# A two-layer recurrence with an expert mixture behind it: second layer five steps behind the first, first block at step 10, weight splits at steps 8 to 27

## The chip, the cores and the metric

The kernel runs on 1 core of one Trainium2 chip. The metric is the device time in microseconds of one execution; a change is judged by the median of several executions of the kernel before and of the kernel after. Engines are named as in the profile: PE is TensorE (PEld its weight loads), DVE is VectorE, ACT is ScalarE, POOL is GpSimd, SP is SyncE.

## What is computed

The input `x` is 32 sequences of 32 steps of 128 features, all in float32. Four layers follow, each added to its input:

```
x = x + rnn(x, h0=cond, Wx0, Wh0, b0)      # h[t] = tanh(x[t] @ Wx + b + h[t-1] @ Wh)
x = x + rnn(x, h0=cond, Wx1, Wh1, b1)      # the same form, with its own weights
x = x + moe(x, cond)                       # gate over 4 experts (top 2) and a shared expert
x = x + demod(x, cond, weight)             # ((x * ys) @ weight) * d
```

In the expert layer each expert is `gelu(x @ w1 + b1) @ w2 + b2` with 512 hidden features. A gate takes the means of `x` over the whole sequence and two parts of it. Expert 1 is left out in the middle third of the steps and expert 2 in the first third. The fourth layer scales each output column by `d`, an inverse square root worked out from `cond` and the weight.

## The kernel before, in words

Everything lies transposed, with features on the partitions and (step, batch) on the free axis, so that one step is 32 columns. One loop over `s` from 0 to `ALL_STEPS`, written out on each engine in its own order, sets the order of all work. Every engine takes its instructions strictly in that order, and semaphores join them.

**The two recurrences.** In step `s` PE does the recurrent product of the first layer for `t = s` (`recurrent_one`, line 724) and that of the second layer for `t = s - LAG` (`recurrent_two`, line 736). ACT adds the bias and takes the tanh of each (lines 320 and 324). Each recurrent product adds to an input product that was put in PSUM before it for a group of 4 steps: `input_one(g)` (line 701, from the transposed tokens `xT`) and `input_two(g)` (line 713, from `x1T`, the first layer's output). `WX0_STEP` and `WX1_STEP` say in which step an input product is issued ahead of its group; a group not listed there is issued right before the first recurrent product of the group. The second layer's input needs `x1T`, which DVE makes for a whole group (`x1_piece(g)`, line 446, in step `4g + 3`), and PE waits for it in front of the product:

```
                pe.wait_ge(x1_ready, g + 1)
                nc.tensor.matmul(rnn_view(1, t), wx1_sb[:], x1T[:, t * B:(t + G) * B], start=True, ...
```

**Around them.** `X_CHUNKS` says in which step tokens are transposed by PE (line 687) and copied by DVE (line 382). `WARM_STEP[s]` is the number of filler products of 512 bf16 columns (line 665) in step `s`. The list of biases (lines 844 and 614), the sums for the fourth layer (lines 851, 428, 433 and three Newton rounds of lines 438 to 440) and the gate's inputs have fixed steps.

**The expert layer.** The work is cut into 12 units (expert, range of steps) of 4 blocks of 128 hidden features, 48 blocks in all. Block `k` has its up product in step `FILL0 + 2k` (line 757, or lines 759 to 761) and its down product in step `FILL0 + 2(k + 3) + 1` (line 782, or lines 786 to 788); ACT's gelu is line 334. The first two units and the last are done in plain float32. All others are done as three products of split numbers: each operand is cut into a high and a low part. DVE makes these parts: of the weights of one expert in `split_up` and `split_down` (lines 393, 395 and 400, 402), of the second layer's output `x2T` in two halves (`x2_round`, `x2_rest`, lines 467 and 472, in steps `X2_SPLIT` and one later), and of each hidden block (lines 483, 487). `SPLIT_STEP[e]` holds the steps in which DVE does the two halves of an expert's weights, and `SPLIT_ORDER` the order in which their semaphores count.

Within one step DVE's order is: `x1_piece`, `x2_quad` (line 455, the second layer's output), token copies, bias list, inputs and sums of the fourth layer, Newton rounds, gate inputs, `x2_round` or `x2_rest`, weight splits, hidden split, shared unit.

Up to step 31 both layers run, then the second alone until step `T + LAG - 1`. After that the blocks and the gate are left, and the fourth layer at the end.

Of the kernel before, what the change touches and what calls it, by code (L numbers as in the profile page):

```python
# [13 lines left out]
SHARED = E  # L14


LAG = 6
STEPS = T + LAG
G = 4
FILL0 = LAG + 5  # L20
AHEAD = 3
# [20 lines left out]

WEIGHT_ORDER = [SHARED, 0, 3, 1, 2]

X_CHUNKS = [(0, 1, 0, None), (1, 2, 1, 1), (2, 4, 2, 3), (4, 8, 0, 4)]
SPLIT_ORDER = [SHARED, 3, 1, 0, 2]
SPLIT_STEP = {SHARED: (11, 13), 3: (17, 20), 1: (25, 27), 0: (29, 31), 2: (32, 34)}
WX0_STEP = {1: 2, 2: 6, 3: 10, 4: 14}
WX1_STEP = {0: 5, 1: 9, 2: 12}


X2_SPLIT = [LAG + 16, LAG + 32]


WARM_START, WARM_WAIT = 7, 2
WARM_STEP = [2, 2, 1, 1, 0, 1, 0, 0, 1, 0, 1, 0, 1, 0, 1, 0]
LIST_STEP, DEMOD_STEP = 8, 7
PSUM_FROM = 15
PLAIN_UNITS = 2
# [8 lines left out]
def build(nc, x, cond, wx0, wh0, b0, wx1, wh1, b1, gate_w, gate_b, time_w, time_b,  # L68
# [4 lines left out]
    with ctx:  # L73
# [70 lines left out]
        def rnn_view(layer, t):  # L144

            group = t // G
            bank = hid_ps[3] if layer == 0 and group in (1, 3) else hid_ps[2] if layer == 1 and group == 1 else rnn_ps[layer]
            return bank[:, 0:G * B].rearrange("p (s b) -> p s b", s=G)
# [38 lines left out]
        def end_step(u):  # L187
            return FILL0 + 2 * (u * NB + NB - 1 + AHEAD) + 1

        early_units = [u for u in routed_units if end_step(u) < GATE_END]  # L190
        late_units = [u for u in routed_units if end_step(u) >= GATE_END]
        weight_rank = {e: i for i, e in enumerate(SPLIT_ORDER)}

# [6 lines left out]
        def xT_chunks(t):  # L200
            return sum(1 for k0, _, _, _ in X_CHUNKS if k0 * TPT < t)

# [12 lines left out]
        def x2_at(s):  # L215
            return (s - LAG) // G if s >= LAG and (s - LAG) % G == G - 1 else None

# [93 lines left out]
        def _(act):  # L311
# [5 lines left out]
            def recurrent(s):  # L317
                if s < T:
                    act.wait_ge(pre1_ready, s + 1)
                    nc.scalar.activation(h1[:, s + 1, :], rnn_view(0, s)[:, s % G, :], ACT.Tanh, bias=rnn_bias[0]).then_inc(tanh1_done, 1)  # L320
                t = s - LAG
                if t >= 0:
# [45 lines left out]
        def _(dve):  # L368
# [10 lines left out]
            def tokens_out(c):  # L379
                k0, k1, bank, _ = X_CHUNKS[c]  # L380
                dve.wait_ge(x_ps, c + 1)
                nc.vector.tensor_copy(xT[:, k0 * P:k1 * P], hid_ps[bank][:, 0:(k1 - k0) * P]).then_inc(xT_ready, 1)
# [8 lines left out]
            def split_up(e):  # L391
                dve.wait_ge(up_in[e], 16)
                nc.vector.tensor_copy(up_hi[:, e, :], up_raw[:, e, :]).then_inc(up_top, 1)
                dve.wait_ge(up_top, weight_rank[e] + 1)
                nc.vector.tensor_tensor(up_lo[:, e, :], up_raw[:, e, :], up_hi[:, e, :].bitcast(f32),
                                        ALU.subtract).then_inc(up_ready, 1)

            def split_down(e):
                dve.wait_ge(dn_in[e], 16)
                nc.vector.tensor_copy(dn_hi[:, e, :, :], dn_raw[:, e, :, :]).then_inc(dn_top, 1)  # L400
                dve.wait_ge(dn_top, weight_rank[e] + 1)
                nc.vector.tensor_tensor(dn_lo[:, e, :, :], dn_raw[:, e, :, :], dn_hi[:, e, :, :].bitcast(f32),
                                        ALU.subtract).then_inc(dn_ready, 1)
# [46 lines left out]
            def x2_quad(q):  # L450
                t0, t1 = q * G, q * G + G
                cols = slice(t0 * B, t1 * B)
                dve.wait_ge(tanh2_done, t1)
                dve.wait_ge(x1_ready, q + 1)
                nc.vector.tensor_tensor(x2T[:, cols].rearrange("p (t b) -> p t b", b=B),
                                        x1T[:, cols].rearrange("p (t b) -> p t b", b=B),
                                        h2[:, t0 + 1:t1 + 1, :], ALU.add).then_inc(x2_sum, 1)
                for i, (a, b) in enumerate(((0, HEAD), (HEAD, WRIST), (WRIST, T))):
                    if t0 < b <= t1:
                        dve.wait_ge(x2_sum, q + 1)  # L460
                        nc.vector.tensor_reduce(sums[:, i, :], x2T[:, a * B:b * B].rearrange("p (t b) -> p b t", b=B),
                                                AX.X, ALU.add).then_inc(gate_step, 1)
# [6 lines left out]
            def x2_rest(h):  # L469
                cols = slice(h * N // 2, (h + 1) * N // 2)  # L470
                dve.wait_ge(x2_top, h + 1)
                nc.vector.tensor_tensor(x2_lo[:, cols], x2T[:, cols], x2_hi[:, cols].bitcast(f32),
                                        ALU.subtract).then_inc(x2_ready, 1)
# [129 lines left out]
            for s in range(ALL_STEPS):  # L603
                if s < STEPS:
                    if x1_at(s) is not None:
                        x1_piece(x1_at(s))
                    if x2_at(s) is not None:
                        x2_quad(x2_at(s))
                for c, (_, _, _, at) in enumerate(X_CHUNKS):
                    if s == at:  # L610
# [17 lines left out]
                for h in range(2):  # L628
                    if s == X2_SPLIT[h]:
                        x2_round(h)  # L630
                    if s == X2_SPLIT[h] + 1:
                        x2_rest(h)
                for e in SPLIT_ORDER:
                    if SPLIT_STEP[e][0] == s:
                        split_up(e)
                    if SPLIT_STEP[e][1] == s:
                        split_down(e)
# [24 lines left out]
        def _(pe):  # L662
            def keep_warm(n, into=y_ps[0]):
                for _ in range(n):
                    nc.tensor.matmul(into[:].rearrange("p (r c) -> p r c", c=P), warm_src[:],  # L665
                                     warm_src[:].rearrange("p (r c) -> p r c", r=1).broadcast_to([P, 512 // P, P]), start=True, stop=True)
# [11 lines left out]
            def tokens_in(c):  # L678
                k0, k1, bank, _ = X_CHUNKS[c]
                if c == 1:  # L680
                    pe.wait_ge(x_next_in, 16)
                if c >= 2:
                    pe.wait_ge(x_rest_in, 16 * TPT)
                if c == 3:
                    pe.wait_ge(xT_ready, 1)
                for k in range(k0, k1):
                    last = nc.tensor.transpose(hid_ps[bank][:, (k - k0) * P:(k - k0 + 1) * P], x_tok[:, k, :], ident[:])
                last.then_inc(x_ps, 1)

            def input_one(g):  # L690

                t = g * G
                if g == 0:
                    pe.wait_ge(wx0_in, 16)
                if g == 1:
                    pe.wait_ge(condT_ready, 1)
                    pe.wait_ge(h2_start, 1)
                pe.wait_ge(xT_ready, xT_chunks(t + G))
                if g >= 2:
                    pe.wait_ge(tanh1_done, t if g >= 5 else t - G)  # L700
                nc.tensor.matmul(rnn_view(0, t), wx0_sb[:], xT[:, t * B:(t + G) * B], start=True, stop=False, skip_group_check=True)  # L701

            def input_two(g):

                t = g * G
                if g == 0:
                    pe.wait_ge(wx1_in, 16)
                if g == 1:
                    pe.wait_ge(xT_ready, 3)
                if g >= 2:  # L710
                    pe.wait_ge(tanh2_done, t if g >= 3 else t - G)
                pe.wait_ge(x1_ready, g + 1)
                nc.tensor.matmul(rnn_view(1, t), wx1_sb[:], x1T[:, t * B:(t + G) * B], start=True, stop=False, skip_group_check=True)  # L713

            def recurrent_one(t):

                if t % G == 0 and t // G not in WX0_STEP:
                    input_one(t // G)
                if t == 0:
                    pe.wait_ge(wh0_in, 16)  # L720
                    pe.wait_ge(h1_start, 1)
                else:
                    pe.wait_ge(tanh1_done, t)
                nc.tensor.matmul(rnn_view(0, t)[:, t % G, :], wh0_sb[:], h1[:, t, :],  # L724
                                 start=False, stop=True, skip_group_check=True).then_inc(pre1_ready, 1)

            def recurrent_two(t):

                if t % G == 0 and t // G not in WX1_STEP:
                    input_two(t // G)  # L730
# [94 lines left out]
            for s in range(ALL_STEPS):  # L825
                if s < T:
                    recurrent_one(s)
                if LAG <= s < STEPS:
                    recurrent_two(s - LAG)
                for c, (_, _, _, at) in enumerate(X_CHUNKS):  # L830
                    if s == at:
                        tokens_in(c)
                for g, at in WX0_STEP.items():
                    if s == at:
                        input_one(g)
                for g, at in WX1_STEP.items():
                    if s == at:
                        input_two(g)
                if s < len(WARM_STEP):
                    keep_warm(WARM_STEP[s])  # L840
                if s == LIST_STEP:
# [55 lines left out]
```

## Time and profile before

| what | value |
|---|---|
| median of 3 executions | 93.45 us (93.23 to 105.02) |
| the profiled execution | 93.77 us, its span 91.9 us, granted clock 0.995 |
| PE busy | 84.8 us, 92% of the span |
| DVE busy | 62.1 us, 68% |
| ACT busy | 59.0 us, 64% |
| POOL busy | 17.0 us, 19% |

The span runs from the first to the last instruction; the profiled execution's own time is 1.87 us more than it. Busy times of PE are of pipelined matmuls whose ends are modelled, so they say which engine is full and not how well it is used. In the timeline each line has a start, a duration, an engine, a line of the kernel, the operation with its output and input, a count, and in brackets the idle time of the engine before it and what ended that. One fp32 matmul of the program shows as two passes ("x2").

### The profile page before, as it was taken

Reading aid. Unit: us, or ns where it says so; the run is one execution under the profiler, and the core shown is the slowest. Engines: PE = TensorE matmul, PEld = TensorE weight load, DVE = VectorE, ACT = ScalarE, POOL = GpSimd, SP = SyncE. Lnnn points to the kernel's source line nnn. Section 1 sums busy time; section 2 is a strip of 40 time slices with the busy share of each in tenths; the row PEclk is TensorE's granted clock in tenths of the full one; section 3 lists DMA queues with packets and bytes.
Section 4 is the critical chain, followed back from the end, with each engine's and each line's share of the span. In section 5 each row is a group of like instructions: output and inputs, shape, how many; then the busy total and the mean of one; then the engine's idle time right before and its main releaser. Section 6 shows DMA issues by size and latency. Waiting matters only on the chain.

```text
span 91.9 us, 1557 instructions
## 1 busy us (share of the span) xinstructions
PE 84.8 (92%) x494; PEld 70.5 (77%) x494; DVE 62.1 (68%) x164; ACT 59.0 (64%) x146; POOL 17.0 (19%) x30
## 2 busy tenths in 40 slices
PE   5999999999999999999799999999999999999800
PEld 1366889789999996878488898888888889999600
DVE  0022624999967999999985889674663848659820
ACT  0513466677776776555579989798988999923000
POOL 5870000000000000000000000199250233770000
PEclk9999999999999999999999999999999999999997
DMA  0585899300000000000000000000000000000221
GB/s 10 161 207 145 273 302 345 96 0 0 0 7 0 0 7 0 0 0 0 0 0 0 0 0 7 0 0 0 0 0 0 4 0 0 0 11 13 78 85 52
DMA packets 6246, 4.14 MB, mean 45 GB/s; under 512 B 515, under 2 KB 5566, under 8 KB 6238
## 3 DMA queue, kind: packets, MB, share of 16 engines
q1 hardware_dynamic: 5862, 3.82, 14.2%
q0 software_dynamic: 192, 0.14, 0.6%
q10 hardware_dynamic: 184, 0.08, 0.3%
q8 instruction: 4, 0.07, 0.3%
q14 instruction: 4, 0.03, 0.1%
HBM read 3.52 MB, written 0.52 MB: 44 GB/s over the span
## 4 chain that ended last, share of the span: by engine, by line
PE 89%; ACT 3%; DVE 1%; issue 1%; DVEq 0%
PE hid_ps L759 9%; PE y_ps L786 8%; PE hid_ps L761 8%; PE hid_ps L760 8%; PE y_ps L788 8%; PE y_ps L787 8%; PE y_ps L665 7%; PE rnn_ps L736 6%; PE rnn_ps L724 5%; PE hid_ps L757 5%; PE y_ps L782 4%; PE hid_ps L724 2%; PE rnn_ps L713 2%; ACT hid L334 2%; PE rnn_ps L701 2%; PE rnn_ps L799 1%
## 5 line engine op out<-in xcount | busy, mean ns | idle before, releaser
L487 DVE TENSOR_TENSOR hid_lo<-hid_ps,hid_hi 128x512 fp32r<-128x512 f32 (+3 forms) x29 | 17.5, 606 | 10.0 <-ACT hid_hi L339 9.5
L334 ACT ACTIVATE hid_ps<-hid_ps,bias_col 128x512 f32<-128x512 f32 (+3 forms) x29 | 17.3, 595 | 4.1 <-PE hid_ps L761 2.8
L339 ACT ACTIVATE hid_hi<-hid_ps 128x512 fp32r<-128x512 f32 (+3 forms) x29 | 15.4, 532 | 0.9
L759 PE MATMUL hid_ps<-x_hi,up_hi 128*128 128x512 f32 (+3 forms) x36 | 13.6, 378 | 0.7 <-issue 0.7
L786 PE MATMUL y_ps<-hid_hi,dn_hi 128*128 128x512 f32 (+3 forms) x36 | 13.6, 377 | 0.0
L334 ACT ACTIVATE hid<-hid_ps,bias_col 128x128 f32<-128x128 f32 (+4 forms) x19 | 9.4, 496 | 5.9 <-PE hid_ps L757 2.9
L761 PE MATMUL hid_ps<-x_hi,up_lo 128*128 128x512 f32 (+3 forms) x36 | 13.0, 360 | 0.0
L760 PE MATMUL hid_ps<-x_lo,up_hi 128*128 128x512 f32 (+3 forms) x36 | 13.0, 360 | 0.0
L787 PE MATMUL y_ps<-hid_hi,dn_lo 128*128 128x512 f32 (+3 forms) x36 | 12.9, 358 | 0.0
L788 PE MATMUL y_ps<-hid_lo,dn_hi 128*128 128x512 f32 (+3 forms) x36 | 12.9, 358 | 0.0
L320 ACT ACTIVATE h<-rnn_ps,cond_col 128x32 f32<-128x32 f32 x24 | 6.8, 285 | 7.7 <-PE rnn_ps L724 7.7
L736 PE MATMUL rnn_ps<-h,wh_sb 128*128 128x32 f32 x56 | 10.4, 268 | 0.4 <-ACT h L324 0.4
L285 POOL TENSOR_TENSOR w_ys<-w_bc,ysT 128x32 f32<-128x32 f32 x1 | 0.3, 257 | 53.1 <-DVE w_bc L656 53.1
L736 PEld LDWEIGHTS rnn_ps<-h,wh_sb 128*128 128x128 f32 x56 | 8.5, 190 | 1.5 <-ACT h L324 1.2
L724 PEld LDWEIGHTS rnn_ps<-h,wh_sb 128*128 128x128 f32 x48 | 7.6, 189 | 2.1 <-ACT h L320 1.3
L665 PE MATMUL y_ps<-warm_src 128*128 128x512 bf16 x20 | 8.1, 491 | 1.1 <-DVE warm_src L369 1.1
L324 ACT ACTIVATE h<-rnn_ps,cond_col 128x32 f32<-128x32 f32 x28 | 8.0, 286 | 1.3 <-PE rnn_ps L736 1.2
L724 PE MATMUL rnn_ps<-h,wh_sb 128*128 128x32 f32 x48 | 8.6, 261 | 0.2 <-ACT h L320 0.2
L759 PEld LDWEIGHTS hid_ps<-x_hi,up_hi 128*128 128x128 f32 x36 | 6.8, 188 | 2.0 <-issue 1.1
L280 POOL TENSOR_TENSOR mix<-mix,wy 128x512 f32<-128x512 f32 (+2 forms) x5 | 5.8, 1151 | 10.5 <-DVE wy L519 7.3
L761 PEld LDWEIGHTS hid_ps<-x_hi,up_lo 128*128 128x128 f32 x36 | 6.8, 188 | 0.9
L788 PEld LDWEIGHTS y_ps<-hid_lo,dn_hi 128*128 128x128 f32 x36 | 6.8, 188 | 0.9
(142 smaller groups left out, 145.8 us busy)
## 6 DMA issues: line engine op xcount, KB each, us to landing
up_raw<-in_L_cond_ew SPq DMA_DIRECT2D x4, 256.0 KB, 5.9
dn_raw<-in_L_cond_ew SPq DMA_DIRECT2D x4, 256.0 KB, 5.8
out<-o_sb SPq DMA_DIRECT2D x7, 64.0 KB
x_tok<-in_x SPq DMA_DIRECT2D x4, 96.0 KB, 2.9
up_raw<-in_L_cond_sw SPq DMA_DIRECT2D x1, 256.0 KB, 2.7
dn_raw<-in_L_cond_sw SPq DMA_DIRECT2D x1, 256.0 KB, 3.1
x_tok<-in_x SPq DMA_DIRECT2D x2, 64.0 KB
wh_sb<-in_L_cond_Wh SPq DMA_DIRECT2D x2, 64.0 KB, 2.9
```

Source lines behind the costliest of these rows:

```text
L334: nc.scalar.activation(gelu_out(k, n), hid_ps[k % HPS][:, 0:n], ACT.Gelu_apprx_tanh, bias=bias_col[:, e * NB + j:e * NB + j + 1]).then_inc ...
L339: nc.scalar.activation(hid_hi[:, k % HB, 0:n], gelu_out(k, n), ACT.Identity).then_inc(hid_top_act, 1)
L487: nc.vector.tensor_tensor(hid_lo[:, k % HB, 0:n], gelu_out(k, n), hid_hi[:, k % HB, 0:n].bitcast(f32), ALU.subtract).then_inc(hid_ready, 1)
L665: nc.tensor.matmul(into[:].rearrange("p (r c) -> p r c", c=P), warm_src[:], warm_src[:].rearrange("p (r c) -> p r c", r=1).broadcast_to([P ...
L724: nc.tensor.matmul(rnn_view(0, t)[:, t % G, :], wh0_sb[:], h1[:, t, :], start=False, stop=True, skip_group_check=True).then_inc(pre1_ready, 1)
L736: nc.tensor.matmul(rnn_view(1, t)[:, t % G, :], wh1_sb[:], h2[:, t, :], start=False, stop=True, skip_group_check=True).then_inc(pre2_ready, 1)
L759: nc.tensor.matmul(o, up_hi[:, e, w], x2_hi[:, c0:c0 + n], start=True, stop=False)
L760: nc.tensor.matmul(o, up_hi[:, e, w], x2_lo[:, c0:c0 + n], start=False, stop=False)
L761: nc.tensor.matmul(o, up_lo[:, e, w], x2_hi[:, c0:c0 + n], start=False, stop=True).then_inc(hid_mm, 1)
L786: nc.tensor.matmul(o, dn_hi[:, e, j, :], h_hi, start=j == 0, stop=False)
L787: nc.tensor.matmul(o, dn_lo[:, e, j, :], h_hi, start=False, stop=False)
L788: last = nc.tensor.matmul(o, dn_hi[:, e, j, :], h_lo, start=False, stop=j == NB - 1)
```

## The change

Seven tables and constants are changed, and no function. The second layer runs 5 steps behind the first in place of 6, so `FILL0`, the first block's step, is 10 in place of 11, and all steps that are worked out from these two come one earlier; the first layer's steps stay. The input products that are issued ahead come up to one step earlier (five of the seven). The last token chunk (4 transposes) goes from step 4 to step 6. The weight splits, in steps 11 to 34 before, stand in steps 8 to 27, with expert 0 second in place of fourth. Two filler products are added, in steps 7 and 13.

```diff
-LAG = 6
+LAG = 5
-X_CHUNKS = [(0, 1, 0, None), (1, 2, 1, 1), (2, 4, 2, 3), (4, 8, 0, 4)]
-SPLIT_ORDER = [SHARED, 3, 1, 0, 2]
-SPLIT_STEP = {SHARED: (11, 13), 3: (17, 20), 1: (25, 27), 0: (29, 31), 2: (32, 34)}
-WX0_STEP = {1: 2, 2: 6, 3: 10, 4: 14}
-WX1_STEP = {0: 5, 1: 9, 2: 12}
+X_CHUNKS = [(0, 1, 0, None), (1, 2, 1, 1), (2, 4, 2, 3), (4, 8, 0, 6)]
+SPLIT_ORDER = [SHARED, 0, 3, 1, 2]
+SPLIT_STEP = {SHARED: (8, 10), 0: (12, 13), 3: (15, 17), 1: (19, 21), 2: (25, 27)}
+WX0_STEP = {1: 2, 2: 5, 3: 9, 4: 13}
+WX1_STEP = {0: 4, 1: 8, 2: 12}
-WARM_STEP = [2, 2, 1, 1, 0, 1, 0, 0, 1, 0, 1, 0, 1, 0, 1, 0]
+WARM_STEP = [2, 2, 1, 1, 0, 1, 0, 1, 1, 0, 1, 0, 1, 1, 1, 0]
```

## Rows read from the trace of the kernel before

**Rows 1.** The page, part 1: busy time and share of the span by engine.

```profile
PE 84.8 (92%) x494; PEld 70.5 (77%) x494; DVE 62.1 (68%) x164; ACT 59.0 (64%) x146; POOL 17.0 (19%) x30
```

**Rows 2.** Chain of waits: start, length, engine, tile, line, count.

```profile
14.35 0.30 PE hid_ps L701 x2
14.65 0.22 PE y_ps L665
14.87 0.14 PE rnn_ps L724 x2
```

**Rows 3.** Busy time of each engine in the stretch from 15.37 to 24.07 us.

```profile
15.37:24.07 8.70, 8.55 (x67) 7.74 (x65) 8.25 (x30) 6.34 (x25) 0.00 (x0) 1.00 0.18 53
```

**Rows 4.** Timeline of DVE, steps 8 to 19.

```profile
13.14 0.28 DVE L428 TENSOR_SCALAR s_eps<-y_ps 128x128 f32<-128x128 f32 x1
...
15.37 0.29 DVE L446 TENSOR_TENSOR x1T<-xT,h 128x128 f32<-128x128 f32 x1 [1.15 <-ACT h L320]
...
16.04 0.42 DVE L393 CAST up_hi<-up_raw 128x512 fp32r<-128x512 f32 x1
...
17.10 0.22 DVE L433 TENSOR_SCALAR newton<-s_eps 128x128 int32<-128x128 int32 x1
...
17.70 0.42 DVE L400 CAST dn_hi<-dn_raw 128x512 fp32r<-128x512 f32 x1
...
18.76 0.28 DVE L438 TENSOR_TENSOR newton<-demod 128x128 f32<-128x128 f32 x1
...
19.62 0.28 DVE L446 TENSOR_TENSOR x1T<-xT,h 128x128 f32<-128x128 f32 x1
...
21.86 0.42 DVE L393 CAST up_hi<-up_raw 128x512 fp32r<-128x512 f32 x1
...
22.93 0.28 DVE L438 TENSOR_TENSOR newton<-demod 128x128 f32<-128x128 f32 x1
...
23.78 0.28 DVE L446 TENSOR_TENSOR x1T<-xT,h 128x128 f32<-128x128 f32 x1
```

**Rows 5.** Timeline of PE, step 22: the fifth input product of the second layer.

```profile
24.68 0.47 PE L713 MATMUL rnn_ps<-x1T,wx_sb 128*128 128x128 f32 x2
```

**Rows 6.** Timeline, 38 to 45 us: the end of the second layer and what follows.

```profile
38.68 0.69 ACT L334 ACTIVATE hid<-hid_ps,bias_col 128x512 f32<-128x512 f32 x1 [0.50 <-PE hid_ps L761]
...
38.85 0.42 DVE L400 CAST dn_hi<-dn_raw 128x512 fp32r<-128x512 f32 x1
...
39.92 0.42 DVE L483 CAST hid_hi<-hid 128x512 fp32r<-128x512 f32 x1
...
40.05 0.29 ACT L324 ACTIVATE h<-rnn_ps,cond_col 128x32 f32<-128x32 f32 x1 [0.50 <-PE rnn_ps L736]
...
40.98 0.28 DVE L455 TENSOR_TENSOR x2T<-x1T,h 128x128 f32<-128x128 f32 x1
...
43.80 0.68 DVE L472 TENSOR_TENSOR x_lo<-x2T,x_hi 128x512 fp32r<-128x512 f32 x1
...
44.59 0.48 PE L759 MATMUL hid_ps<-x_hi,up_hi 128*128 128x512 f32 x1 [0.67 <-issue]
```

**Rows 7.** The page, part 6: DMA of the experts' down weights, median time to landing.

```profile
dn_raw<-in_L_cond_ew SPq DMA_DIRECT2D x4, 256.0 KB, 5.8
```

**Rows 8.** Timeline: the last weight load that SP issues.

```profile
12.78 0.44 SPq L242 DMA_DIRECT2D dn_raw<-in_L_cond_ew  x1
```

**Rows 9.** Chain of waits: filler products at the start and after it.

```profile
1.06 3.17 PE y_ps L665 x7
...
6.04 0.43 PE y_ps L665 x2
```

**Rows 10.** Stretches behind the last matmul; the number after POOL's is the granted clock.

```profile
88.00:89.00 1.00, 0.00 (x0) 0.00 (x0) 0.00 (x0) 0.00 (x0) 0.00 (x0) 1.00 0.28 83
...
91.00:92.00 1.00, 0.00 (x0) 0.00 (x0) 0.00 (x0) 0.00 (x0) 0.00 (x0) 0.50 0.01 3
```

## The prediction, made before the kernel after was run

> **What bounds the kernel now.** I read the page's engine row first: PE is busy 92% of the span [rows 1]. The chain of waits, read next, runs through PE nearly everywhere up to 44 us: pieces of recurrent products (0.14), input products (0.30) and fillers (0.22) stand end to end [rows 2]. So a step of the recurrences costs what PE has to do in it, and a removed step gives back only the gaps of PE, not its work.
>
> Then I asked for stretches. Between the third and the fifth piece of `x1T` DVE is busy 8.25 of 8.70 us [rows 3]: it is as full as PE there. Its timeline shows why that matters. DVE takes its queue in order; `x1T` pieces come at 15.37, 19.62 and 23.78, and between the first and the last there is no gap [rows 4]. PE's fifth input product of the second layer starts at 24.68 [rows 5], and `x1T` for it was ready at 23.78 + 0.28 = 24.06: 0.62 us to spare. The reader should see that this small reserve joins two full engines.
>
> The last view is the end of the recurrences. The last tanh of the second layer ends at 40.05 + 0.29 = 40.34, but DVE adds it only at 40.98, and the low part of the second half of `x2T` follows at 43.80 to 44.48; PE waits 0.67 us for it, up to 44.59 [rows 6]. DVE is late there because the down weights of expert 2 are split from 38.85 on and the hidden split behind them starts at 39.92, though its gelu ended at 38.68 + 0.69 = 39.37 [rows 6].
>
> **The change part by part.** *One step less.* PE's work up to the fifth input product is the same but for one recurrent product less (0.14, or some 0.25 where its operand comes late) and two fillers more (2 x 0.22) [rows 2]. Blocks, input products and layer 2 come in the same number. With no other wait PE would reach that product 0.2 to 0.3 us later by work, less what gaps close. The gaps are small by [rows 3]: 8.70 - 8.55 = 0.15 in that stretch; I bound them by 0 and 0.9 and take 0.6, as the first ten steps hold little work. PE then is there at about 24.4.
>
> *Input products ahead, tokens later, fillers.* Their work is counted above; they only change which step holds it. The tokens moved to step 6 are needed in step 13, and their copy on DVE ends in step 7 ahead of the second `x1T` piece: hidden, with little to spare, and if not hidden it is PE's few tenths in a stretch where DVE decides (below).
>
> *Weight splits, DVE.* This is the term that decides. A half of a split (high and low part) takes 17.10 - 16.04 = 1.06 us; 18.76 - 17.70 gives the same, and 22.93 - 21.86 = 1.07 [rows 4].
>
> (a) Anchor. Before, DVE idled 1.15 us ahead of the `x1T` piece at 15.37 [rows 4]. Now both halves of the shared expert (2 x 1.06 = 2.12) stand between the sums at 13.14 and that piece. The sums follow the bias list, which PE transposes in step 8; an input product (0.30) and a filler (0.22) [rows 2] are now ahead of it, so I put them 0.45 later, at 13.6. With 0.28 for themselves the piece starts at 13.6 + 0.28 + 2.12 = 16.0 instead of 15.37. Bounds 15.6 (no delay of the list) and 16.3.
>
> (b) From the third piece to the fifth. Before: 23.78 - 15.37 = 8.41 without a gap, with three halves in it (shared up and down, expert 3 up) [rows 4]. Now four: expert 0 up and down (steps 12, 13), expert 3 up and down (15, 17). All else is the same list: gate inputs, first guess, three Newton rounds, two `x2T` pieces and a sum over steps. So 8.41 + 1.06 = 9.47, and some 0.2 for a wait on the tanh of the second layer in step 12, which is close by (0 to 0.4). The fifth piece starts at 16.0 + 9.67 = 25.7, ends at 25.98, and PE's product starts at 26.0.
>
> (c) PE, at about 24.4, so waits 1.6 us in step 21. Its queue is in order: behind the product are that step's second-layer product, the down product, and the first layer's next step, so ACT has nothing to do either. Against the row of before the product is 26.0 - 24.68 = 1.3 late. Bounds: +1.0 and +1.7. PE's own gains and fillers of the first 20 steps vanish in this wait.
>
> (d) The rest of the recurrences has the same PE work as before plus one first-layer product (0.14) and its tanh; the next `x1T` pieces (steps 23, 27, 31) come within a tenth or two of PE's need by the same sum. I take +0.1; bounds 0 and +0.5.
>
> (e) The gain at the end. In steps 29 to 34 no weights are split any more; the last split is in step 27. The hidden split behind which the last `x2T` piece stood can start with its gelu, 39.92 - 39.37 = 0.55 earlier, and the wait of 0.67 shrinks by 0.55 to about 0.1. Bounds: 0 and 0.67.
>
> *DMA.* No issue is moved. The last weight load is issued at 12.78 [rows 8] and such loads land 5.8 after issue [rows 7], so at about 18.6; the splits of experts 3, 1 and 2 come after 20. Cost nothing. POOL's queue is untouched; it waits for the gate until much later.
>
> Sum: +1.3 + 0.1 - 0.55 = +0.85 on the span of 91.9, and on the profiled execution's 93.77 it gives 94.6. The median is 0.32 below that execution, so I forecast 94.3, 0.9% slower, which is no change by the measure of 2% (about what a measurement of this kernel can tell). The ends are 1.0 + 0 - 0.67 = +0.3 and 1.7 + 0.5 - 0 = +2.2: 93.8 to 95.6.
>
> **The rivals.** *Faster, by the step.* If DVE keeps up and PE reaches step 21's product unhindered at 24.4, the terms are -0.3 + 0.1 - 0.6 = -0.8: 92.6. For it: the splits leave steps 29 to 34, where DVE was late. Against it: DVE would have to find 1.6 us in a stretch in which it idled under half a microsecond [rows 3]. It decides if the fifth `x1T` piece starts before 24.2. Chance 0.15. A gain of over 2% (1.9 us) would need every gap of PE up to 45 us to close as well: 0.04 at most.
>
> *Slower, by the clock.* While PE waits in step 21 its clock could fall from 2.4 to 1.2 GHz. The rows show both levels: seven fillers at the start took 3.17, that is 0.45 each, and two at 6.04 took 0.43 together, 0.22 each [rows 9]. The Trainium skill, "TensorE: Matmul & The Clock Gate", section "HAM oscillation — how this bites in real kernels", says that waits between bursts of matmuls let the clock fall, so that the next burst starts cold. If it fell and took as long to come back as at the start (1.06 to about 5.7, an estimate from where the fillers change length), half of 4.6 us of PE's work would be lost: +2.3 on top of +0.85, so 96.6. Against it: nothing ran on PE in 88 to 89 us, behind its last work, and the clock granted there was still 1.00; it was 0.50 only in 91 to 92 [rows 10]. It decides only if the wait is much longer than I work out. Chance 0.07.
>
> *The change doesn't do what it says*: that a split finds its weights not landed is excluded by the DMA rows, so I give it nothing of its own.
>
> **How the numbers follow.** Forecast (DVE late in step 21, partly given back at 44 us) 0.76, of which about 0.08 lies over 2% (above 95.3) at the upper ends of (c) and (d); faster by the step 0.15, of which 0.04 over 2%; clock 0.07; 0.02 elsewhere within 2%. So faster 0.04, same 0.81, slower 0.15. The range runs from 92.8, which takes in most of the second case, to 95.6, the end of the first; what lies outside is the clock and the fastest part of the second case.
>
> **What would show it.** In the profile after: DVE without a gap from the sums to the fifth `x1T` piece; that piece at about 25.7; PE idle for over 1 us ahead of the fifth input product on line 713, with DVE's line 446 as its releaser; no split of weights behind step 27, and the wait ahead of line 759 near 45 us under 0.3. I am wrong if PE goes through step 21 without that wait, if the fifth piece starts before 25, or if the wait at 45 us stays and the sum comes to over +1.5.

## The result and the profile after

The kernel after takes 95.23 us (median of 5 executions; those that were compared took 95.23, 95.03 and 94.97), the kernel before 93.38 us beside it. The ratio is 1.0174, with a 95% interval from 1.0134 to 1.0215: slower by 1.3 to 2.2%. Here and below, executions of 97.8 us and more, most of them with a mean granted clock of 0.89 or less, are left out of every ratio. The profiled execution of after took 95.23 us with a span of 93.4, against 93.77 and 91.9 before: +1.5 us of span where +0.85 was worked out. It lies in the range, and the likeliest sum was little more than half of what came.

The page of after, busy time by engine: PE does the work of [rows 1], in a longer span.

```profile
PE 84.7 (91%) x496; PEld 70.5 (75%) x496; DVE 62.4 (67%) x164; ACT 58.9 (63%) x146; POOL 17.0 (18%) x30
```

The timeline of DVE after, which answers to [rows 4]:

```profile
13.36 0.28 DVE L428 TENSOR_SCALAR s_eps<-y_ps 128x128 f32<-128x128 f32 x1
13.56 0.42 DVE L393 CAST up_hi<-up_raw 128x512 fp32r<-128x512 f32 x1
...
15.68 0.29 DVE L446 TENSOR_TENSOR x1T<-xT,h 128x128 f32<-128x128 f32 x1
...
16.69 0.29 DVE L455 TENSOR_TENSOR x2T<-x1T,h 128x128 f32<-128x128 f32 x1 [0.25 <-ACT h L324]
...
20.28 0.28 DVE L446 TENSOR_TENSOR x1T<-xT,h 128x128 f32<-128x128 f32 x1
...
23.58 0.42 DVE L400 CAST dn_hi<-dn_raw 128x512 fp32r<-128x512 f32 x1
...
25.50 0.28 DVE L446 TENSOR_TENSOR x1T<-xT,h 128x128 f32<-128x128 f32 x1
```

The reader is to see DVE go from the sums to the fifth `x1T` piece with one gap of 0.25 us, and that piece at 25.50 where it was at 23.78. PE waits for it. The timeline of all engines after, at the places of [rows 5] and [rows 6]:

```profile
25.93 0.46 PE L713 MATMUL rnn_ps<-x1T,wx_sb 128*128 128x128 f32 x2 [0.90 <-DVE x1T L446]
...
42.06 0.29 ACT L324 ACTIVATE h<-rnn_ps,cond_col 128x32 f32<-128x32 f32 x1 [0.50 <-PE rnn_ps L736]
...
42.49 0.28 DVE L455 TENSOR_TENSOR x2T<-x1T,h 128x128 f32<-128x128 f32 x1
...
45.32 0.69 DVE L472 TENSOR_TENSOR x_lo<-x2T,x_hi 128x512 fp32r<-128x512 f32 x1
...
46.11 0.47 PE L759 MATMUL hid_ps<-x_hi,up_hi 128*128 128x512 f32 x1 [0.17 <-issue]
```

Three differences make up the whole. The fifth input product starts at 25.93 instead of 24.68 [rows 5]: +1.25, of which 0.22 is there already in step 9 (13.15 against 12.93). From there to the eighth one it is +0.81, by the stretches below. From the eighth to the first product on line 759 behind the recurrences (44.59 in [rows 6]) it is -0.54. The sum is +1.52.

Stretches of PE before, cut at its fifth to eighth input product and at line 759 (length, busy time and count, granted clock, DMA share, GB/s):

```profile
24.68:28.45 3.77, 3.77 (x31) 1.00 0.01 4
28.45:32.62 4.17, 4.17 (x33) 1.00 0.00 0
32.62:36.43 3.81, 3.65 (x25) 1.00 0.02 4
36.43:44.59 8.16, 7.29 (x39) 1.00 0.00 0
```

The same stretches after:

```profile
25.93:29.98 4.05, 3.88 (x28) 1.00 0.01 4
29.98:34.43 4.45, 4.39 (x34) 1.00 0.00 0
34.43:38.49 4.06, 3.91 (x27) 1.00 0.01 4
38.49:46.11 7.62, 7.24 (x38) 1.00 0.00 0
```

The first three stretches, of four steps each, are 0.25 to 0.28 longer than before, and only a part of it is shown as idle time. They are not of one kind: the first two hold an input product of line 701 each, the third holds none. To see where the first +0.28 goes, read start against start. First the kernel before, timeline of PE and ACT, one pair of steps:

```profile
26.43 0.38 PE L701 MATMUL rnn_ps<-xT,wx_sb 128*128 128x128 f32 x2
...
26.63 0.47 ACT L334 ACTIVATE hid<-hid_ps,bias_col 128x256 f32<-128x256 f32 x1 [0.23 <-PE hid_ps L757]
...
27.00 0.28 ACT L320 ACTIVATE h<-rnn_ps,cond_col 128x32 f32<-128x32 f32 x1
27.01 0.47 PE L782 MATMUL y_ps<-hid,dn_raw 128*128 128x128 f32 x2
...
27.33 0.41 PE L724 MATMUL rnn_ps<-h,wh_sb 128*128 128x32 f32 x2
```

And the kernel after:

```profile
27.87 0.47 ACT L334 ACTIVATE hid<-hid_ps,bias_col 128x256 f32<-128x256 f32 x1 [0.23 <-PE hid_ps L757]
...
28.03 0.47 PE L782 MATMUL y_ps<-hid,dn_raw 128*128 128x128 f32 x2
28.24 0.28 ACT L320 ACTIVATE h<-rnn_ps,cond_col 128x32 f32<-128x32 f32 x1
...
28.66 0.46 PE L701 MATMUL rnn_ps<-xT,wx_sb 128*128 128x128 f32 x2 [0.17 <-ACT h L320]
```

In both kernels the first layer's tanh (line 320) stands on ACT behind the gelu of the block that came up the step before (line 334), and PE cannot go on with the first layer until it is done: the recurrent product needs its result, and in the kernel line 701, from its sixth group on, waits for all earlier tanh of the layer as well. Before, the input product of line 701 lay between the up product and the down product, so PE came to the end of the down product (0.32 from 27.01 to 27.33) just as the tanh ended. After, line 701 comes behind the down product. That step has less for PE to do, PE arrives early, and from the down product to the next start it is 0.63 us (28.03 to 28.66). The input product itself then lengthens the step of the up product, which had no wait to fill. That is theory A for the +0.81. Its rivals were the moved splits and the work itself.

The other two stretches of after, timeline of PE:

```profile
32.28 0.68 PE L782 MATMUL y_ps<-hid,dn_raw 128*128 128x256 f32 x2
33.02 0.46 PE L701 MATMUL rnn_ps<-xT,wx_sb 128*128 128x128 f32 x2
...
35.39 0.32 PE L724 MATMUL rnn_ps<-h,wh_sb 128*128 128x32 f32 x2
...
36.38 0.30 PE L724 MATMUL rnn_ps<-h,wh_sb 128*128 128x32 f32 x2
```

In the second, it is 0.74 from the down product to line 701, where before the next first-layer product came 0.52 behind the same down product (30.98 to 31.50); this is the same place, though no wait is printed there. The third is another matter. It holds two recurrent products of the first layer, where the stretch of before holds one, at 33.58. That product takes 0.14, and the other 0.11 is spread over starts that come some hundredths later. So theory A can account for 0.56 of the 0.81. Another 0.14 is work that the prediction had counted in its term (d), and no run explains the last 0.11.

### The profile page after: what moved, and what is told of

It reads as the page before. It is cut to its first block, busy times and chain, and to the rows that moved or that the text cites. A ratio compares the mean times of both kernels' runs of the same rounds, so it can differ in the third digit from the quotient of the medians.

```text
span 93.4 us, 1561 instructions
## 1 busy us (share of the span) xinstructions
PE 84.7 (91%) x496; PEld 70.5 (75%) x496; DVE 62.4 (67%) x164; ACT 58.9 (63%) x146; POOL 17.0 (18%) x30
## 4 chain that ended last, share of the span: by engine, by line
PE 75%; DVE 5%; ACT 4%; DMA 4%; SPq 3%; issue 2%; DVEq 0%; ACTq 0%
PE hid_ps L759 9%; PE y_ps L786 8%; PE hid_ps L760 8%; PE hid_ps L761 8%; PE y_ps L787 7%; PE y_ps L788 7%; PE rnn_ps L736 5%; DMA x_tok<-in_x 4%; PE hid_ps L757 4%; PE y_ps L782 3%; PE rnn_ps L724 3%; ACT hid L334 3%; PE rnn_ps L713 2%; PE y_ps L665 2%; PE hid_ps L724 2%
## 5 line engine op out<-in xcount | busy, mean ns | idle before, releaser
L736 PE MATMUL rnn_ps<-h,wh_sb 128*128 128x32 f32 x56 | 10.4, 268 | 0.4 <-ACT h L324 0.2
L724 PE MATMUL rnn_ps<-h,wh_sb 128*128 128x32 f32 x48 | 8.0, 250 | 0.3 <-ACT h L320 0.3
L786 PEld LDWEIGHTS y_ps<-hid_hi,dn_hi 128*128 128x128 f32 x36 | 6.8, 188 | 0.9
```

The lines of the kernel that those rows point to most:

```text
L736: nc.tensor.matmul(rnn_view(1, t)[:, t % G, :], wh1_sb[:], h2[:, t, :], start=False, stop=True, skip_group_check=True).then_inc(pre2_ready, 1)
L786: nc.tensor.matmul(o, dn_hi[:, e, j, :], h_hi, start=j == 0, stop=False)
```

## The experiments

**The kernel after with the old splits** (lag 5, block 0 at step 10).

```diff
-SPLIT_ORDER = [SHARED, 0, 3, 1, 2]
-SPLIT_STEP = {SHARED: (8, 10), 0: (12, 13), 3: (15, 17), 1: (19, 21), 2: (25, 27)}
+SPLIT_ORDER = [SHARED, 3, 1, 0, 2]
+SPLIT_STEP = {SHARED: (11, 13), 3: (17, 20), 1: (25, 27), 0: (29, 31), 2: (32, 34)}
```

> The kernel after with the weight splits back in the steps and order of before (steps 11 to 34); everything else as after. Theory A (two terms: DVE late in step 21 because of the early splits, and some 0.9 us lost later because the blocks one step earlier put the first layer's input products of steps 20, 24 and 28 into the steps of the up products): the wait ahead of the fifth input product on line 713 falls from 0.90 to under 0.2 and that product starts at about 24.9 instead of 25.93; the loss from there to the end of the second layer stays (+0.7 to +0.9 against before); the late wait ahead of line 759 is back at 0.5 to 0.7. Span about 92.8, 0.6 less than after. Rival B (all loss comes from DVE's splits): the later loss goes too, span 92.2 or less.

Measured: ratio 1.0196 [1.0090, 1.0302], spans 94.0 (profiled) and 93.1. Timeline of PE:

```profile
13.62 0.41 PE L724 MATMUL rnn_ps<-h,wh_sb 128*128 128x32 f32 x2
...
24.01 0.46 PE L701 MATMUL rnn_ps<-xT,wx_sb 128*128 128x128 f32 x2 [0.17 <-ACT h L320]
...
25.38 0.46 PE L713 MATMUL rnn_ps<-x1T,wx_sb 128*128 128x128 f32 x2
...
37.94 0.46 PE L713 MATMUL rnn_ps<-x1T,wx_sb 128*128 128x128 f32 x2
...
46.63 0.47 PE L759 MATMUL hid_ps<-x_hi,up_hi 128*128 128x512 f32 x1 [1.24 <-issue]
```

The wait for DVE in step 21 is gone, so the early splits made it. From the recurrent product of step 9 to the fifth input product it is 25.38 - 13.62 = 11.76; in after it was 25.93 - 13.15 = 12.78. The early splits cost 1.02 there. From the fifth to the eighth product it is 37.94 - 25.38 = 12.56, exactly as after: the +0.81 is not the splits'. And the late wait is back, at 1.24. The span missed the expected 92.8, since that wait grew and this execution's step 9 began 0.47 later than in after; the other compared execution, with 93.1, was near it.

Before, the same way from step 9 (start at 12.93) to the fifth product took 11.75. So a step less gave nothing up to there, even with DVE out of the way. (The two stretches hold nearly the same work: with lag 5 one input product less and one filler more.)

Taken together, this run says more than its parts. From step 9 to line 759 it is 46.63 - 13.62 = 33.01 here, 46.11 - 13.15 = 32.96 in after and 44.59 - 12.93 = 31.66 before. On lag 5 the new splits take 1.02 at the fifth product and give 1.07 back at the end, so in sum they move nothing, and the two compared executions are no faster than after's. What makes the kernel slower than before is there with the old splits too, 1.35 us of it, and so belongs to the lag, the block's place and the small edits beside them: 0.81 between the fifth and the eighth product, and 0.53 behind the eighth (8.69 against 8.16), where the late wait is longer.

**The new splits alone, lag 6.**

```diff
-SPLIT_ORDER = [SHARED, 3, 1, 0, 2]
-SPLIT_STEP = {SHARED: (11, 13), 3: (17, 20), 1: (25, 27), 0: (29, 31), 2: (32, 34)}
+SPLIT_ORDER = [SHARED, 0, 3, 1, 2]
+SPLIT_STEP = {SHARED: (8, 10), 0: (12, 13), 3: (15, 17), 1: (19, 21), 2: (25, 27)}
```

> The kernel before with the weight splits of after (steps 8 to 27, expert 0 second); everything else as before. Theory A: the fifth input product waits for DVE and starts at about 25.7 instead of 24.68 (+1.0); no loss between it and the end of the second layer (0 to +0.2); the late wait shrinks by 0.55. Span 92.3 to 92.5 against 91.9. Rival B (the splits cause all): the later loss of 0.9 comes as well, span 93.2 or more.

Measured: ratio 1.0054 [1.0013, 1.0094], spans 91.7 to 92.6. The spans lie about the expected 92.3 to 92.5 and under rival B's 93.2. In the profiled execution the granted clock was 0.88 in 20 to 21 us and 0.50 from there on, so the wait at the fifth product cannot be read. Without the lag and the block's place the splits move the time by half a per cent; most of the 1.7% needs the other half of the change.

**Lag 5 with block 0 at step 11**, old splits.

```diff
-FILL0 = LAG + 5
+FILL0 = LAG + 6
```

> As the first kernel of this call (lag 5, splits of before), but the first block at step 11 as before, so that up products stand in odd steps again and the input products of the first layer in steps 20, 24, 28 share their steps with down products. Theory A: the later loss of 0.7 to 0.9 is gone for the most part (0 to 0.3 left); span 0.4 to 0.9 under that of the first kernel, near 92.0. Rival C (the later loss belongs to the second layer's lag itself, its tanh and DVE pieces coming a step earlier): nothing changes against the first kernel.

Measured: ratio 1.0123 [1.0054, 1.0192], profiled span 92.6. Timeline of PE:

```profile
13.21 0.41 PE L724 MATMUL rnn_ps<-h,wh_sb 128*128 128x32 f32 x2
...
24.42 0.46 PE L713 MATMUL rnn_ps<-x1T,wx_sb 128*128 128x128 f32 x2 [0.26 <-DVE x1T L446]
...
36.76 0.49 PE L713 MATMUL rnn_ps<-x1T,wx_sb 128*128 128x128 f32 x2 [0.15 <-ACT h L324]
...
45.46 0.47 PE L759 MATMUL hid_ps<-x_hi,up_hi 128*128 128x512 f32 x1 [0.29 <-issue]
```

Step 9 to the fifth product takes 11.21, 0.54 less than before, but this is no gain: the up product of that step (0.51 from start to start) now comes behind the mark. The place to compare is line 759, with the same block everywhere: 45.46 - 13.21 = 32.25 from step 9, 0.76 less than with block 0 at step 10 and 0.59 more than before, although the gate's product now stands in front of it. So the block's place alone moves this stretch. The fifth to eighth products take 12.34, still 0.59 more than before (+0.22, +0.03 and +0.34 by stretch). With an odd lag one of the two input products always falls into the steps of the up products: line 701 with block 0 at step 10, line 713 with step 11. That fits a loss which moved to the other input product and shrank by 0.22; the lag alone, without its meeting with the up products, is not ruled out for the rest. The time stayed above the expected one.

**Lag 6 with block 0 at step 10.**

```diff
-FILL0 = LAG + 5
+FILL0 = LAG + 4
```

> The kernel before with the first block at step 10 instead of 11; lag 6, splits and all else as before. Up products then share their steps with the input products of both layers. Theory A: from the fifth input product to the end of the second layer PE loses 0.7 to 1.2 us against before (10.9 us there), span 92.3 to 93.2. Rival C: no loss there, span 91.9 or a little less, as the blocks start a step earlier.

The profiled execution's granted clock fell behind 22 us (0.64, then 0.50), and no ratio came of it; one other execution, at a clock of 0.996, took 98.14 (span 96.2). That is slower, as theory A says, but by far more than its 92.3 to 93.2, and from one execution. Up to 22 us the clock was 1.00, and PE's timeline there can be read:

```profile
15.67 0.41 PE L724 MATMUL hid_ps<-h,wh_sb 128*128 128x32 f32 x2 [0.33 <-ACT h L320]
...
17.67 0.41 PE L724 MATMUL hid_ps<-h,wh_sb 128*128 128x32 f32 x2 [0.27 <-ACT h L320]
...
20.04 0.41 PE L724 MATMUL rnn_ps<-h,wh_sb 128*128 128x32 f32 x2 [0.27 <-ACT h L320]
```

Three waits for the first layer's tanh, with the lag and the splits of before. In after there are two of them (0.33 ahead of 15.70 and 0.27 ahead of 19.77), with lag 5 and step 11 one of 0.15, as before. So the block's place makes these early waits. In after they come to 0.60 against 0.15 before; that they took what a step less would have given is likely, not shown: with block 0 at step 11, where they are gone, DVE's wait of 0.26 stands in their place.

**The gelu out of the tanh's way, in after.** The gelu and the hidden split are issued one step later, behind the next step's two tanh.

```diff
-                if slot(s)[0] is not None:
-                    gelu(slot(s)[0])
+                if slot(s - 1)[0] is not None:
+                    gelu(slot(s - 1)[0])
...
-                    hidden_split(slot(s)[0])
+                    hidden_split(slot(s - 1)[0])
```

> The kernel after, with each gelu on ACT (and the hidden split on DVE) one step later, behind the two tanh of the next step instead of ahead of them; nothing else. Theory A (after the fifth input product PE loses 0.8 us because in steps that hold only a down product the next tanh of the first layer waits on ACT behind the gelu, and the input product of steps 24 and 28 and the recurrent product behind it wait for that tanh): the gaps of 0.35 ahead of line 701 go, from the fifth to the eighth input product of layer 2 PE takes 11.8 to 12.1 us instead of 12.56; the wait in step 21 for DVE stays and grows, as PE comes earlier. Span 0.5 to 1.0 under after's. Rival C (the loss belongs to the lag, or PE has that much work): nothing changes, or it gets slower as the hidden parts come later.

Every execution took 103.7 to 106.3 us. Timeline of PE:

```profile
23.26 0.47 PE L782 MATMUL y_ps<-hid,dn_raw 128*128 128x128 f32 x2
23.67 0.46 PE L701 MATMUL rnn_ps<-xT,wx_sb 128*128 128x128 f32 x2
...
26.36 0.62 PE L713 MATMUL rnn_ps<-x1T,wx_sb 128*128 128x128 f32 x2 [1.21 <-DVE x1T L446]
```

The stretches around it, all engines (PE, PEld, DVE, ACT, POOL, then the granted clock):

```profile
25.00:26.00 1.00, 0.15 (x3) 0.04 (x1) 0.93 (x5) 0.29 (x1) 0.00 (x0) 1.00 0.00 0
26.00:27.00 1.00, 0.64 (x4) 0.67 (x5) 0.96 (x4) 0.00 (x0) 0.00 (x0) 0.77 0.03 8
27.00:28.00 1.00, 1.00 (x7) 1.00 (x6) 0.96 (x4) 0.65 (x2) 0.00 (x0) 0.50 0.00 0
```

From the down product to line 701 it is 0.41 here, without a wait; in after the same pair, 22.91 to 23.55, took 0.64 with a wait of 0.17 for the tanh. That is theory A's mechanism in one place, at full clock, by moving the gelu alone; it is still 0.09 more than the 0.32 of before. What it gained went into the wait for DVE, which grew from 0.90 to 1.21, and behind it the clock was at half: the rival of the prediction that after itself did not show. The total says nothing on A.

**The same in the kernel before**, over all steps, and up to step 36 only.

> The kernel before with the same shift of gelu and hidden split by one step. Theory A: before has few such gaps (0.3 in step 16, 0.33 and 0.37 near the end of the second layer), so it gains less than the kernel after: 0.2 to 0.8 us. Rival C: no change or slower.

Measured: ratio 1.0254 [1.0198, 1.0309], profiled span 94.1. The fifth to eighth products took 36.57 - 24.99 = 11.58 against 11.75: 0.17 gained, little, as expected with a lag of 6. The miss is the end. The late wait grew to 1.67, and line 759 came at 45.27, 0.36 later than before when counted from step 9. From there to the end it took 1.5 more than before, with a granted clock of 0.59, 0.50, 0.50 and 0.70 in the four microseconds from 47 on.

```diff
-                if slot(s)[0] is not None:
-                    gelu(slot(s)[0])
+                back = s - 1 if s <= 36 else s
+                if slot(back)[0] is not None:
+                    gelu(slot(back)[0])
```

The hidden split has the same edit.

> The kernel before with the same shift up to step 36 only. Theory A: with a lag of 6 both input products stand in the steps that have no gelu, so there is little to win: 0 to 0.2 us between the fifth and the eighth input product, and the late wait ahead of L759 as in the kernel before (0.7 us), unlike lag6_gelu_behind with 1.67; time 93.2 to 93.5. Rival B: no change at all; either way a clock that stays at 1.00 behind L759.

The profiled execution took 95.29 (span 93.4), and another at a like clock 96.03: slower, not the same. Timeline of PE (line 761 here is 759 of before), then stretches:

```profile
44.78 0.47 PE L761 MATMUL hid_ps<-x_hi,up_hi 128*128 128x512 f32 x1 [1.67 <-issue]
```

```profile
45.00:46.00 1.00, 1.00 (x10) 0.57 (x9) 0.97 (x3) 0.24 (x1) 0.00 (x0) 1.00 0.00 0
46.00:47.00 1.00, 1.00 (x3) 0.81 (x4) 0.87 (x2) 0.97 (x2) 0.00 (x0) 0.54 0.00 0
```

The wait of 1.67 stayed although the late order was that of before: PE came 0.8 earlier, but the last `x2T` addition was at 41.16 against 40.98 [rows 6], so DVE's late chain, not PE, set line 761. My expectation that the wait would go back to 0.7 was wrong. So line 761 came 0.19 later than before, and from there to the end it took 48.6 against 47.3, with the clock at half for some 3 us: most of the loss lies there.

**Lag 5, old splits, gelu behind up to step 35** (the edit above on the first experiment's kernel), meant to measure the whole of the 0.81 without DVE's wait.

> Lag 5 with block 0 at step 10 and the splits at their old steps (as in lag5_old_splits), but up to step 35 the gelu of an up step and the split of its hidden block are issued one step later, behind the next step's two tanh; from step 36 on they are where they were. Theory A (the 0.81 us lost between the fifth and the eighth input product of the second layer come from the first layer's tanh standing behind the gelu on ScalarE): the gaps of 0.17 us and the thin steps ahead of them go, the product ahead of L701 in steps 20 and 24 ends without a wait for ScalarE's h, and the four input products span about 11.8 us instead of 12.56 (the kernel before: 11.75); the span falls by 0.5 to 0.8, to about 92.3 to 93.5. Rival B (the loss lies in the order of the matmuls and weight loads themselves, wherever ScalarE stands): 12.4 or more, span as lag5_old_splits.

Inconclusive: ratio 1.0295 [1.0199, 1.0391], and in the profiled execution the granted clock is 0.89 in 21 to 22 us and 0.50 from 22 on, so the stretch in question cannot be read. The expected 92.3 to 93.5 of span was missed (94.0 to 95.0 at clocks of 0.965 to 0.979). Up to 21 us the clock was 1.00, and there the early waits can be compared (line 726 here is 724 of after):

```profile
15.64 0.41 PE L726 MATMUL hid_ps<-h,wh_sb 128*128 128x32 f32 x2 [0.21 <-ACT h L320]
...
19.57 0.41 PE L726 MATMUL rnn_ps<-h,wh_sb 128*128 128x32 f32 x2 [0.15 <-ACT h L320]
```

With the old splits and the gelu in its place the two waits are 0.33 and 0.27, and from step 9 to the fourth input product of the second layer it is 7.64; here it is 7.40. So the gelu makes a part of the early waits, and another part stays when it is gone: these steps have too little work of PE to cover a tanh.

**Late splits, lag 6**, alone and with the gelu behind: experts 0 and 2 split behind the recurrences.

```diff
-SPLIT_STEP = {SHARED: (11, 13), 3: (17, 20), 1: (25, 27), 0: (29, 31), 2: (32, 34)}
+SPLIT_STEP = {SHARED: (11, 13), 3: (17, 20), 1: (25, 27), 0: (46, 48), 2: (54, 56)}
```

> The kernel before with the weights of experts 0 and 2 split behind the recurrences (steps 46, 48 and 54, 56 instead of 29 to 34); nothing else. If term (e) of the prediction holds (the wait of 0.67 near 44 us comes from those splits), the wait ahead of line 759 shrinks to 0.1 or 0.2 and the span by 0.5; the two experts are first needed in steps 59 and 75, so nothing new waits. If it fails (the wait is the chain from the last tanh through the sums and the split of x2), nothing changes.

> The two changes of the kernels before together, on the kernel before: gelu behind the tanh, and experts 0 and 2 split late. If they remove different waits the gains add: 0.7 to 1.3 us under before. If PE's work is the floor there, less than the larger of the two.

The first gave one comparable execution, 95.22 against a median of 93.83: the expected gain did not come, and one execution is too little to say why. The second: ratio 1.0246 [1.0181, 1.0311], from two executions, like the shifted gelu without the late splits.

**The late chain on DVE, lag 6.** `x_hi` and `x_lo` first, the gate's last reduction behind them.

```diff
-X2_SPLIT = [LAG + 16, LAG + 32]
+X2_SPLIT = [LAG + 16, LAG + 31]
...
-                    if t0 < b <= t1:
+                    if t0 < b <= t1 and b < T:
...
             def gate_sums():
+                nc.vector.tensor_reduce(sums[:, 2, :], x2T[:, WRIST * B:T * B].rearrange("p (t b) -> p b t", b=B),
+                                        AX.X, ALU.add).then_inc(gate_step, 1)
...
-                if s == GATE_STEP - 1:
+                if s == GATE_STEP:
                     gate_sums()
```

> The kernel before, with VectorE's late order changed: the second half of x_hi is rounded one step earlier (straight behind the last x2T addition) and x_lo one step earlier with it, and the reduction of the last third of x2T for the gate (0.86 us) with the three small sums behind it goes behind x_lo. Theory A (the late wait of 0.67 us ahead of L759 is this VectorE chain and nothing else): x_lo is done at about 43.4 instead of 44.5, PE arrives at 43.9 and does not wait, the agg additions end near 44.5 just as L863 comes up, and the span falls by 0.5 to 0.7, to about 91.2 to 91.4; then what the change got back in its term (e) can be had without the change. Rival B (another wait stands right behind it: the gate's sums ahead of L863, or the hidden halves of the next down product): L863 or L786 waits instead and the span falls by less than 0.3.

Measured: ratio 1.0036 [0.9992, 1.0081]. Timeline of PE (761 and 865 are 759 and 863 of before):

```profile
43.24 0.39 PE L761 MATMUL hid_ps<-x_hi,up_hi 128*128 128x512 f32 x1
...
45.18 0.35 PE L865 MATMUL rnn_ps<-gatew_sb,agg 128*32 128x4 f32 x6 [1.08 <-DVE agg L540]
```

The wait ahead of the up product is gone, so it was this DVE chain and nothing else. But the gate's sums are now last, and PE waits 1.08 for them three products later: rival B. The wait was moved, not removed, and moving it was worth nothing, as PE soon needed the next thing in DVE's queue. Setting the gate's product some steps later was not tried.

> The same late order, together with the gelu and hidden splits one step later up to step 36 (as in lag6_gelu_behind_36). Theory A: PE comes to L759 at about 43.1 there and waited 1.67 us; with x_lo done at about 43.5 the wait is 0.4 or less, the granted clock stays at 1.00 behind it, and the span is 0.5 to 1.3 below the kernel before. Rival B: the shift makes the last x2T addition no earlier (41.16 against 40.98), so the layers' chain sets x_lo and all that is won is what the late order wins by itself, 0.5 to 0.7.

Ratio 1.0232 [1.0155, 1.0310], at clocks of 0.965 to 0.982 in the compared executions; the profiled one had a clock of 0.50 from 21 us on, so its late wait cannot be read. None of these kernels beats the kernel before.

## Why the prediction came out as it did

**(a), (b) DVE's queue: right.** The third `x1T` piece came at 15.68 (16.0 was worked out, bounds 15.6 to 16.3), and from it to the fifth it was 9.82 (9.67): one half split more than before, plus the wait for the second layer's tanh, which measured 0.25 (0.2). The fifth piece started at 25.50 (25.7); the two small misses are of opposite sign.

**(c) The product's start: right; PE's own arrival: wrong.** The fifth product came 1.25 later (1.3). I let PE reach it at 24.4 and wait 1.6; it waited 0.90, so it was there at 25.03, and the wait fell short of the 1 us that was to show this term. What failed is the 0.6 for gaps that a step less would close. The old-splits run shows that in sum it closed none: up to that product a step less gave nothing (11.76 against 11.75), while the blocks in even steps brought new waits for the tanh. This did not harm the sum, since DVE was later still. It did harm the rival "faster by the step": with DVE out of the way PE came at 25.38, or 24.91 when step 9 is put where it was in after, and that rival put 24.4.

**(d) The rest of the recurrences: this step failed.** +0.1 was worked out, with a bound of +0.5; it measured +0.81. The counted product is there: it makes 0.14 of the +0.25 in the third stretch. What was put at nothing is where the two input products would stand. One step of lag and one step of block turn the even steps of the up products against the steps of line 701, and this cost 0.28 in each of the first two stretches. The experiments show that the splits have no part in the 0.81 (12.56 with both sets), that the block's place has (12.34 with block 0 at step 11), and, in one place, that most of PE's extra time goes when the gelu leaves the tanh's way (0.64 to 0.41, with 0.32 before). That both 0.28 are this wait is read from the starts, and no run removed them whole; 0.11 of the third stretch stays open.

**(e) The late wait: right in its mechanism.** It fell from 0.67 to 0.17 (0.1), and the stretch up to line 759 from 8.16 to 7.62: -0.54 (-0.55). Booked as what the splits are worth, it was wrong: with the splits put back the wait was 1.24 and the stretch 8.69, so on lag 5 their leaving is worth 1.07, and the lag and the block's place would cost 0.53 there. The sum had no term for that.

**What decided: not the splits.** The prediction called DVE's splits the term that decides, +1.3 less 0.55. Each of the two measured close to that against before, but on lag 5 the splits' cost and gain cancel (33.01 and 32.96 from step 9 to line 759), and putting the old ones back made nothing faster. The slowdown is that of the rest of the change, of the lag and the block's place above all: block 0 at step 11 alone took 0.76 off it up to line 759. The time fell into the range although (d) went past its bound, since the bounds of the other terms left room; that is luck, and no merit of the sum.

**DMA: right**, no split waited for its weights. **The clock rival** did not come in the compared executions of after: PE was idle 0.90 and the clock granted in 25 to 26 us was 1.00. Behind a wait of 1.21, in the run with the shifted gelu, the clock did fall.

## What to carry over

Where two recurrences and a stream of blocks share engines step by step, count not only the work of a step but which kind of step each piece falls into: a lag or a start moved by one turns all of them over. An input product of about 0.3 us cost little in a step in which PE would have waited for ACT, and 0.28 more in the other kind. When two parts of a change are booked as a cost and a gain, run the one without the other: here the gain was worth twice what the comparison with before showed, and ate up the cost. When a wait is taken off a busy engine's chain, list what stands behind it in that queue before booking the gain.

## What the runs showed of the hardware

The length of the last wait alone does not say whether PE's clock stays up. Behind waits of 0.90 (after), 1.08 (gate's sums last) and 1.24 us (old splits) the granted clock was 1.00; behind waits of 1.21 (after with the gelu shifted) and 1.67 (before with the gelu shifted, in both runs) it went to 0.50. The Trainium skill, "TensorE: Matmul & The Clock Gate", section "HAM oscillation — how this bites in real kernels", has a wait between bursts put the clock down, so that the next burst starts at the lower level. The runs with the shifted gelu agree in that it fell, but not at the start of the burst: behind the wait of 1.67 that ended at 44.78, the granted clock was still 1.00 in 45 to 46 us and 0.54 in 46 to 47. The other three waits show no fall.

In six more profiled executions (block 10 with lag 6, the new splits alone, the late splits alone and with the gelu behind, and the two others with the gelu behind that could not be read) the clock fell between 20 and 23 us, with PE busy 0.77 to 1.00 of each microsecond from 19 on. No row shows what set it off, and that stays open.
